# The turned z is kept in fp32 and multiplied with the signs in fp32, in place of two fp16 parts

## What was changed

zT holds the turned z in fp32, written once by ScalarE. VectorE's pass for the low part is gone. The matrix of signs is copied once to fp32 (S32), and the sign product is four fp32 matmuls per tile in place of eight fp16 ones. TensorE waits on ScalarE's copy. On VectorE the small multiplication that makes gr moves up, to the place where the low part was made. The lists of semaphores, which only change names, are left out.

```diff
--- before.py
+++ after.py
@@ -89,7 +89,8 @@
         WC_raw = sb("WC_raw", [P, C, DM])
         zb, w2 = WC_raw[:, 0:2, :], WC_raw[:, 2:4, :]
         w1 = sb("w1", [P, DM])
-        zT = sb("zT", [P, 2, 2, DM], F16)
+        zT = sb("zT", [P, 2, DM])
+        S32 = sb("S32", [P, P])
         qm = sb("qm", [P, DM])
         q16 = sb("q16", [P, 2, DM], F16)
         bC16 = sb("bC16", [P, DM], BF16)
@@ -437,22 +438,18 @@
                 if live(k0, s):
                     wait(dve, x_loaded[s % XS], k0 + 16 * (s // XS) + 16)
                     nc.vector.bn_stats(st_x[:, s % SS, :], xt[:, s % XS, :]).then_inc(bnx_done, 1)
-                if live(k0, t12):
-                    wait(dve, hi2_done, k0 + t12 + 1)
+                if live(k0, t9):
+                    wait(dve, er_done, k0 + t9 + 1)
                     if live(k0, s):
                         wait(dve, bnx_done, k0 + s + 1)
-                    nc.vector.scalar_tensor_tensor(out=zT[:, t12 % 2, 1, :], in0=TB[:, :], scalar=Z_SCALE,
-                                                   in1=zT[:, t12 % 2, 0, :], op0=ALU.mult, op1=ALU.subtract).then_inc(lo2_done, 1)
+                    nc.vector.tensor_scalar(gr[:, t9 % SS, :], r1[:, t9 % SS, :], Gp, None, ALU.mult).then_inc(gr_done, 1)
                 if live(k0, s):
-                    if not live(k0, t12):
+                    if not live(k0, t9):
                         wait(dve, bnx_done, k0 + s + 1)
                     nc.vector.bn_aggr(mv_x[:, s % SS, :], st_x[:, s % SS, :]).then_inc(aggx_done, 1)
                 if live(k0, t14):
                     wait(dve, fev_done, k0 + t14 + 1)
                     nc.vector.bn_stats(st_f[:, t14 % SS, :], FF[t14 % 2][:, :]).then_inc(bnf_done, 1)
-                if live(k0, t9):
-                    wait(dve, er_done, k0 + t9 + 1)
-                    nc.vector.tensor_scalar(gr[:, t9 % SS, :], r1[:, t9 % SS, :], Gp, None, ALU.mult).then_inc(gr_done, 1)
                 if live(k0, s):
                     wait(dve, aggx_done, k0 + s + 1)
                     nc.vector.tensor_scalar(ve_x[:, s % SS, 0:1], mv_x[:, s % SS, 1:2], (1.0 + EPS) / N_SCALE ** 2,
@@ -594,7 +591,7 @@
                     last.then_inc(F_done, 1)
                 if live(k0, t12):
                     wait(pe, bf2_done, k0 + t12 + 1)
-                    wait(pe, lo2_done, k0 + t12)
+                    wait(pe, zT_done, k0 + t12)
                     for c in range(C):
                         last = nc.tensor.transpose(TB[:, c * P:(c + 1) * P], w2[:, t12 % 2, c * P:(c + 1) * P], I128[:, :])
                     last.then_inc(T2_done, 1)
@@ -617,12 +614,13 @@
                         pe.wait_ge(w_lo, C)
                     project(AL, WaT, t5, (t5 // G) % 2, AL_done)
                 if live(k0, t12):
-                    wait(pe, lo2_done, k0 + t12 + 1)
+                    if isinstance(k0, int) and k0 + t12 == 0:
+                        pe.wait_ge(signs_done, 1)
+                    wait(pe, zT_done, k0 + t12 + 1)
                     wait(pe, q_done, k0 + t12)
                     for c in range(C):
-                        for hl in range(2):
-                            last = nc.tensor.matmul(XH[:, c * P:(c + 1) * P], zT[:, t12 % 2, hl, c * P:(c + 1) * P],
-                                                    S128[:, :], start=hl == 0, stop=hl == 1)
+                        last = nc.tensor.matmul(XH[:, c * P:(c + 1) * P], zT[:, t12 % 2, c * P:(c + 1) * P],
+                                                S32[:, :], start=True, stop=True)
                     last.then_inc(XH_done, 1)
                 project_states(k0, t9)
                 if first(k0):
@@ -746,7 +744,9 @@
                 if live(k0, t12):
                     wait(act, T2_done, k0 + t12 + 1)
                     wait(act, XH_done, k0 + t12 - 1)
-                    nc.scalar.activation(zT[:, t12 % 2, 0, :], TB[:, :], ACT.Copy, scale=Z_SCALE).then_inc(hi2_done, 1)
+                    nc.scalar.activation(zT[:, t12 % 2, :], TB[:, :], ACT.Copy, scale=Z_SCALE).then_inc(zT_done, 1)
+                    if isinstance(k0, int) and k0 + t12 == 0:
+                        nc.scalar.activation(S32[:, :], S128[:, :], ACT.Copy).then_inc(signs_done, 1)
                 if live(k0, t13):
                     wait(act, q_done, k0 + t13 + 1)
                     wait(act, F_done, k0 + t13 - 1)
```

More of the change, by code:

```diff
@@ L166, in gated_scan_ternary_block @@
          ty_done, powy_done, x1_done, cy_done, mu_done, sqz_done, tz_done, powz_done, powf_done, nbz_done, z_done, bf1_done,
-         bf2_done, T2_done, hi2_done, lo2_done, XH_done, amax_done, step_done, recip_done, q_done, q16_done, F_done,
+         bf2_done, T2_done, zT_done, signs_done, XH_done, amax_done, step_done, recip_done, q_done, q16_done, F_done,
          fev_done, bnf_done, aggf_done, tf_done, mrf_done, nbf_done, shift_done, final_done) = [sem(n) for n in (
@@ L174, in gated_scan_ternary_block @@
             "powy_done", "x1_done", "cy_done", "mu_done", "sqz_done", "tz_done", "powz_done", "powf_done", "nbz_done",
-            "z_done", "bf1_done", "bf2_done", "T2_done", "hi2_done", "lo2_done", "XH_done", "amax_done", "step_done",
+            "z_done", "bf1_done", "bf2_done", "T2_done", "zT_done", "signs_done", "XH_done", "amax_done", "step_done",
             "recip_done", "q_done", "q16_done", "F_done", "fev_done", "bnf_done", "aggf_done", "tf_done", "mrf_done",
```

## What the kernel has to compute

```python
H = jnp.asarray(_hadamard(IN_FEATURES))      # 512 x 512, entries +-1/sqrt(512)
xh = x @ H                                   # x: the normalized rows, called z in the kernel
xq = _quantize_activations(xh)               # 4 bits, step from the row's largest |xh|
wq = _ternary_quantize_ste(weight)
return jnp.einsum('bsi,oi->bso', xq, wq)
...
x = x + _layernorm(_L0_attn_ref(_layernorm(x, axis=-1), ...), axis=-1)
x = x + _layernorm(_L0_ffn_ref(_layernorm(x, axis=-1), L0_ffn_weight), axis=-1)
```

## The kernel as it stood

| | before |
|---|---|
| median of three runs | 1393.28 us |
| profiled execution, time / span | 1394.45 / 1392.7 us |
| TensorE matmuls busy | 1273.4 us, 91% |
| VectorE busy | 1209.0 us, 87% |
| GpSimd busy | 1114.0 us, 80% |
| ScalarE busy | 936.7 us, 67% |
| TensorE weight loads busy (overlap the matmuls) | 645.2 us, 46% |
| chain that ended last | TensorE 78%, VectorE 7%, issue 4%, GpSimd 3%, ScalarE 3% |
| sum over the ternary scales, fp32, once (L529) | 4 calls, 8 records of 275 ns |
| sign matmuls into XH (L624) | 1024 x 220 ns |
| high part, ScalarE (L749) | 128 x 589 ns |
| low part, VectorE (L444) | 128 x 691 ns |

### Profiler output for the unedited kernel

One profiled execution on the slowest core, in us unless ns is written; L12 is line 12 of the kernel. 1 busy time (PEld: TensorE's weight loads), 2 busy tenths in 40 slices (PEclk: granted clock), 3 DMA queues, 4 the chain that ended last, 5 costly groups with the idle time before them and its releaser, 6 DMA issues.

```text
span 1392.7 us, 25816 instructions
## 1 busy us (share of the span) xinstructions
PE 1273.4 (91%) x6732; PEld 645.2 (46%) x6856; DVE 1209.0 (87%) x3783; ACT 936.7 (67%) x1587; POOL 1114.0 (80%) x1438
## 2 busy tenths in 40 slices
PE   3269999999999999999999999999999999999973
PEld 2024555554555445554554545454455545555541
DVE  5485899998999899998999989998999989999896
ACT  4435777776777677776677767676777767777663
POOL 5555888888888888888888878887888878888662
PEclk8679999999999999999999999999999999999995
DMA  7021333434343434343434343434333443343122
GB/s 229 16 46 46 73 95 92 100 90 93 92 98 91 98 88 99 87 105 83 98 89 100 95 89 92 99 88 92 96 95 91 100 88 95 92 99 83 51 57 68
DMA packets 250014, 124.44 MB, mean 89 GB/s; under 512 B 214432, under 2 KB 214560, under 8 KB 249888
## 3 DMA queue, kind: packets, MB, share of 16 engines
q1 hardware_dynamic: 249888, 122.85, 36.7%
HBM read 38.90 MB, written 33.55 MB: 52 GB/s over the span
## 4 chain that ended last, share of the span: by engine, by line
PE 78%; DVE 7%; issue 4%; POOL 3%; ACT 3%; DMA 2%; SPq 2%; DVEq 0%; ACTq 0%; POOLq 0%
PE YY L580 22%; PE UU L562 22%; PE AL L562 21%; PE FF L592 6%; PE XH L624 4%; PE TB L599 3%; DMA nT<-n 2%; DVE hf L379 1%; SPq L946 1%; POOL n L862 1%; SPq L951 1%; POOL xt L808 1%; POOL hf L814 1%; DVE YY L397 1%; DVE FF L430 1%
## 5 line engine op out<-in xcount | busy, mean ns | idle before, releaser
L562 PE MATMUL UU<-nT,WBT 128*128 128x512 f16 x1536 | 361.1, 386 | 53.9 <-DMA nT<-n 27.3
L580 PE MATMUL YY<-WCT,hT 128*128 128x512 f16 x1536 | 352.4, 379 | 6.5
L562 PE MATMUL AL<-nT,WaT 128*128 128x512 f16 x1536 | 352.9, 379 | 0.0
L562 PEld LDWEIGHTS UU<-nT,WBT 128*128 128x128 f16 x1536 | 150.7, 99 | 217.5 <-issue 39.5
L562 PEld LDWEIGHTS AL<-nT,WaT 128*128 128x128 f16 x1536 | 150.5, 98 | 182.5 <-issue 2.1
L580 PEld LDWEIGHTS YY<-WCT,hT 128*128 128x128 f16 x1536 | 150.3, 98 | 166.5
L854 POOL TENSOR_TENSOR dx<-n,Dbc 128x512 f32<-128x512 f32 x128 | 162.4, 1269 | 74.2 <-ACT n L740 50.1
L768 ACT ACTIVATE ob<-xt,nb_f 128x512 f32<-128x512 f32 x128 | 92.5, 722 | 182.7 <-DVE nb_f L463 182.7
L379 DVE TENSOR_TENSOR_SCAN hf<-al,hf,UU 128x512 f32<-128x512 f32 x120 | 153.5, 1279 | 54.1 <-ACT UU L780 28.0
L774 ACT ACTIVATE al<-AL,cols 128x512 f32<-128x512 f32 x128 | 99.5, 777 | 99.5 <-PE AL L562 99.5
L857 POOL TENSOR_TENSOR hT<-hf,hT 128x512 f16<-128x512 f32 x128 | 148.5, 1160 | 19.3 <-ACT hT L734 19.2
(11 more groups left out here) (140 smaller groups left out, 2417.1 us busy)
## 6 DMA issues: line engine op xcount, KB each, us to landing
xt<-in_L_attn_x_dram SPq DMA_DIRECT2D x128, 256.0 KB, 2.7
out_dram<-ob SPq DMA_DIRECT2D x128, 256.0 KB, 2.2
nT<-n SPq DMA_TRANSPOSE x256, 2.5
qT<-q SPq DMA_TRANSPOSE x128, 2.4
hf<-in_L_attn_W_alpha_w_dram SPq DMA_DIRECT2D x4, 256.0 KB, 5.1
hf<-in_L_attn_W_B_w_dram SPq DMA_DIRECT2D x4, 256.0 KB, 6.6
WC_raw<-in_L_attn_W_C_w_dram SPq DMA_DIRECT2D x1, 1024.0 KB, 8.5
FW_raw<-in_L_ffn_weight_dram SPq DMA_DIRECT2D x1, 1024.0 KB, 11.8
```

Of the source, the lines that this page charges most:

```text
L562: last = nc.tensor.matmul(bk[:, :], WT[:, wh, c, (a % G) * P:(a % G + 1) * P], nT[:, i_par, nh, c, :], start=p == 0 and c == 0, stop=p == ...
L580: last = nc.tensor.matmul(YY[n % 2][:, :], hT[:, par, hh, c, i * P:(i + 1) * P], WCT[:, wh, c, :], start=False, stop=c == C - 1 and hh == 1)
```

## Forecast, written ahead of the run

The prediction took TensorE to bound the steady stretch and summed 1393.3 us + 37 for TensorE's fp32 product - 12 for waits given back by the lighter VectorE to about 1418 us, range 1405 to 1430.

## Timing with the edit

The edit cost 2.9% of the run time.

The change makes the kernel slower: 1434.97 us median (1432.56 to 1435.33, four runs) against 1393.41 us (1393.15 to 1395.04), a ratio of 1.0292 with a 95% interval of 1.0274 to 1.031. That is 41.6 us more. The profiled execution of after took 1432.56 us with a span of 1430.8 us.

The account below looks back on a forecast made before the run.

Parts of the forecast that it names:

- The direction: Whole kernel: the change makes it slower, about 1418 us from 1393.3 us; chance of slower 0.91, same 0.03, faster 0.06.
- the bound: Steady stretch: TensorE bounds the kernel, busy 295.33 of 300 us, VectorE 276.31, with TensorE holding 78% of the chain of waits.
- halving the number of matmul calls: Sign product on TensorE: four fp32 calls per tile in place of eight fp16 ones; the halving saves nothing.
- the two records: Preparation's fp32 matmuls: four calls leave eight records, so each goes through twice; the group takes 0.97 us.
- TensorE's term: Sign product on TensorE: 0.97 us in fp32 against 0.67 us, taken as +0.29 us a tile, +37 us over 128 tiles.
- the 12 us that come back: Filling and draining: VectorE's order is shorter by some 0.7 us in each of roughly 15 to 20 beats, returning 12 us.
- ScalarE's copy in fp32: ScalarE's copy of the turned z: may take a little longer than 589 ns, on an engine 67% busy.
- The strongest way to the other side: Sign product: hidden fp32 loads, 0.05 us more a tile (6 us), lighter VectorE returns 16 us; 1383 us; chance of faster 0.06.

## Review

### Why the prediction was wrong

**The direction and the bound were right.** The prediction said that TensorE bounds the steady stretch, that halving the number of matmul calls saves nothing, and that the kernel becomes slower. TensorE was busy 295.33 of 300 us before and 297.14 of 300 us after, one fp32 call in place of four took no more than about 0.04 us off a tile, and the time went from 1393.41 to 1434.97 us.

**The main cause of the slowdown is that four fp32 matmul calls hold TensorE 0.90 us per tile where eight fp16 calls held it 0.45 us.** TensorE's time from one tile to the next, where it waits for nothing (the quiet beat), goes from 9.73 to 10.18 us, and 128 tiles at 0.445 us, the unrounded difference, are 57 us. With only the fp32 product put into the kernel before, VectorE still making the low part, the kernel took 1440.49 us against 1393.94 us, 46.6 us more. Each fp32 call left two records that start about 0.11 us apart, where the fp16 calls start 0.45 / 8 = 0.056 us apart. So one fp32 call of 128 columns takes as long as four fp16 calls, and it replaces two. The prediction took the two records for going through twice; together they lasted as long as four fp16 calls. What costs is the columns that stream: with one fp32 call of 512 columns and two weight loads in place of four calls and eight loads, the sign product still took 0.85 us. The Trainium skill, "FP8 and Floating Point Precision", section "TensorE Precision Notes", says of true FP32 that it goes in "4 passes through PE array"; the traces agree, by 0.90 us for four calls against 0.45 us for eight. The Trainium skill, "TensorE: Matmul & The Clock Gate", section "Wait — 56ns, not 53.3ns?", has matmuls of 128 columns start 55.6 ns apart at 2.4 GHz; the 0.056 us here, at granted clock 1.00, agree.

**The step that failed first is the size of TensorE's term, +0.29 us a tile and +37 us in all.** The prediction compared 0.67 us for the fp16 sign product with 0.97 us for the preparation's fp32 product of the same shape. The 0.97 us were fair, if slightly high (0.90 us in the steady beats). The 0.67 us were not those of the sign product: the next group with a record was the state product, and between the two runs a bias matmul of 0.21 us, which left 4 matmul records for 128 executions. With the bias matmul taken out, the same interval measured 0.45 us and the kernel took 1359.46 us. The trace before had the hint: 128 weight loads of the bias operand, 12.5 us in all, and only 4 matmuls (1.5 us) on the same line. So the difference of 0.30 us lacked the 0.22 us of the bias matmul (0.67 - 0.45) and held some 0.07 us too much from the preparation: the true term is 0.45 us a tile, 57 us in all.

**The second is where the 12 us that come back were placed.** The prediction gave them to the lighter VectorE, with some 0.7 us in each of 15 to 20 beats of the filling and the draining. About 15 us came back (57 - 41.6), and most of them have another source.

VectorE's half of the change alone (no low part, its new order, the product left in fp16) was worth 2.6 us: 1391.36 us against 1393.94 us, nearly all of it in the draining beats (seven of them in 44.0 us, against 46.65 us). TensorE had waited for the low part in seven beats only, all in the draining. The sign product's wait fell from 12.3 to 5.5 us in that kernel, but the next wait, for the turned q, rose from 3.4 to 10.1 us: in the draining the path to q was behind it. On top of the fp32 product VectorE's half was worth about 5 us: the kernel with the fp32 product alone lost 46.6 us and the one with the whole change 41.6 us.

The other 10 us came back with the fp32 product itself, where the loop of 16 beats jumps back to its start. TensorE's waits there, between 200 and 1300 us, sum to 17.8 us before, 6.7 us after, and 7.5 us with the fp32 product alone. Two beats at each jump are longer than the quiet beat. The second takes 10.53 to 10.56 us before, after, and with either half alone, whether the quiet beat is 9.73 or 10.18 us, so there the fp32 product costs nothing. (With one wide fp32 call it takes 10.14 us, no longer than the quiet beat.) The first takes 12.3 us on average before and 12.4 us with VectorE's half alone, but 11.4 us after and 11.5 us with the fp32 product alone. VectorE's pause ahead of the first scan of a new round (idle for nothing that the profile shows) goes the same way: 26.1 us in six jumps before and 26.9 us with VectorE's half alone, 18.1 us after and 18.5 us with the fp32 product alone. That the shorter pause is what shortens the beat is likely but not shown: without the bias product the pause is 17.0 us and TensorE still waits 6.5 us for the scan, against 7.9 us before and 0.8 us after. Why the pause depends on what TensorE runs is open; no run here tells it.

**ScalarE's copy in fp32 was expected to take a little longer than 589 ns.** It takes 588 ns (median of 128), so the width of its output costs nothing here.

**The strongest way to the other side**, fp32 loads hidden behind their neighbours so that a tile costs 0.05 us, took the weight loads for the price. They are hidden, nearly: eight of them or two differ by 0.04 us. The price is in the columns, and hiding loads could not have saved it.

In sum: 1393.4 + 57 - 15 = 1435 us, where the prediction had 1393.3 + 37 - 12 = 1418 us. The TensorE term was 20 us too small. The return was 3 us too small, which took a little off the first error, and it was for the most part put down to the wrong cause.

### What to carry to other kernels

Count matmuls in passes times columns, not in calls: here an fp32 call cost four fp16 calls of the same shape, so a split into a high and a low fp16 part, which needs two, is half the price on TensorE. The pass on another engine that makes the low part costs little as long as TensorE is the bound: here it was 88 us of VectorE's work, and without it and in the new order the kernel was 2.6 to 5 us shorter. When a group's time is taken as the distance to the next group, check that nothing runs in between: compare the counts of weight loads and matmuls on the lines around it, and take a beat in which all records are there. A wait that ends a stage can be removed and be worth little, since the next one behind it in the same chain takes its place; look for that one before the saving is booked.

### What the runs showed of the hardware that was not expected

The jump at the end of a loop has a price that other engines' work changes. VectorE stood idle 26.1 us in six jumps before and 26.9 us with its own pass removed, but 18.5 us with TensorE's fp32 product and 17.0 us without the bias matmul, with VectorE's own order of work as before in both of these. TensorE's own pause at the jumps went from 4.7 us in the changed kernel to 14.7 us with one wide fp32 call per tile in place of four. The twelve beats at the jumps took 14 us more (145.8 us against 131.6 us), and so a kernel with fewer TensorE instructions became 9 us slower. What sets these pauses is open.
